# Three partial sums, 143 tiles, shorter VectorE work, and inverse roots on GpSimd in a mixture-of-experts block

**Trace summary.** One profiled execution on the slowest core, in us unless ns is written; L12 is line 12 of the kernel. 1 busy time (PEld: TensorE's weight loads), 2 busy tenths in 40 slices (PEclk: granted clock), 3 DMA queues, 4 the chain that ended last, 5 costly groups with the idle time before them and its releaser, 6 DMA issues.

```text
span 787.5 us, 13641 instructions
## 1 busy us (share of the span) xinstructions
PE 649.6 (82%) x3818; PEld 421.0 (53%) x3818; DVE 540.7 (69%) x1595; ACT 460.9 (59%) x933; POOL 397.0 (50%) x300
## 2 busy tenths in 40 slices
PE   5887999599998745353999999999999999997460
PEld 2444647375565544321666666666666666664240
DVE  3626697768798877642677777777777777770993
ACT  2777786447557524221677777776777667762242
POOL 0012214754746636666566666666666656664111
PEclk9989998879999956557999999999999999997555
DMA  7956854799622212443877777777777766754987
GB/s 247 422 238 103 171 95 67 216 314 347 177 87 103 97 65 82 144 144 112 191 140 110 114 110 112 113 113 112 110 108 112 112 107 104 111 56 78 350 153 105
DMA packets 111896, 115.28 MB, mean 146 GB/s; under 512 B 31730, under 2 KB 101506, under 8 KB 110162
## 3 DMA queue, kind: packets, MB, share of 16 engines
q0 software_dynamic: 35456, 50.35, 37.7%
q1 hardware_dynamic: 76370, 64.07, 27.3%
HBM read 55.07 MB, written 59.31 MB: 145 GB/s over the span
## 4 chain that ended last, share of the span: by engine, by line
PE 58%; DVE 19%; issue 6%; ACT 5%; DMA 4%; another core or an unknown queue 4%; SPq 2%; POOL 0%; POOLq 0%; DVEq 0%; ACTq 0%
PE PS L666 8%; PE PS L667 8%; PE PS L668 8%; PE PS L525 6%; PE PS L674 4%; PE PS L655 4%; PE PS L686 4%; PE PS L687 4%; PE PS L688 4%; PE PS L558 3%; PE PS L550 2%; DMA W<-w_dn 2%; DVE small L1061 2%; DVE W L1251 2%
## 5 line engine op out<-in xcount | busy, mean ns | idle before, releaser
L980 POOL DMA_INDIRECT sums<-arena x144 | 222.3, 1544 | 130.1 <-DMA sums<-arena 74.7
L954 POOL DMA_INDIRECT routed<-arena,small x128 | 144.4, 1128 | 93.2 <-DVE small L1202 48.7
L1373 DVE TENSOR_SCALAR arena<-PS,small 128x256 f32<-128x256 f32 x144 | 78.3, 544 | 105.0 <-ACT arena L913 75.8
L525 PE MATMUL PS<-arena 128*128 128x512 f32 x256 | 128.2, 643 | 8.6 <-ACT arena L740 8.3
L740 ACT ACTIVATE arena<-PS 128x512 f16<-128x512 f16 (+1 forms) x180 | 105.1, 590 | 49.7 <-PE PS L566 15.5
L913 ACT ACTIVATE arena<-PS,small 128x256 f32<-128x256 f32 x144 | 68.1, 473 | 111.2 <-PE PS L668 92.7
L666 PE MATMUL PS<-W,arena 128*128 x288 | 111.3, 387 | 0.0
L667 PE MATMUL PS<-W,arena 128*128 x288 | 111.1, 386 | 0.0
L668 PE MATMUL PS<-W,arena 128*128 x288 | 110.9, 385 | 0.0
L525 PEld LDWEIGHTS PS<-arena 128*128 128x128 f32 x256 | 50.2, 207 | 60.6 <-issue 58.2
L686 PE MATMUL PS<-W,arena 128*128 x288 | 78.8, 274 | 3.0 <-DVE arena L1363 2.3
(11 more groups left out here) (180 smaller groups left out, 1061.3 us busy)
## 6 DMA issues: line engine op xcount, KB each, us to landing
arena<-routed SPq DMA_DIRECT2D x144, 128.0 KB
W<-w_gu SPq DMA_DIRECT2D x8, 1024.0 KB, 23.4
W<-neg_mem POOLq DMA_DIRECT2D x16, 512.0 KB
sums<-zero SPq DMA_DIRECT2D x2, 4096.0 KB
W<-sums SPq DMA_DIRECT2D x16, 512.0 KB, 8.8
X<-x SPq DMA_DIRECT2D x8, 512.0 KB, 4.8
W<-w_dn SPq DMA_DIRECT2D x4, 1024.0 KB, 11.3
out<-X SPq DMA_DIRECT2D x8, 512.0 KB
```

The costliest lines, as they stand in the source:

```text
L525: last = mm(PS[:, 2 + c % 2, :], WcT[:, k, c * P:(c + 1) * P], xT[:, k, :], start=(k == 0), stop=(k == KT - 1))
L954: pool.indirect_dma_start(routed, bass.IndirectOffsetOnAxis(ap=idx, axis=0), rows[b][:, jk // TOPK, :], None).then_inc(rows_sent[lane], 16)
L980: pool.indirect_dma_start(sums[j % SUMS], bass.IndirectOffsetOnAxis(ap=dst[j % MU], axis=0), yb[u], None, compute_op=ALU.add).then_inc(y_s ...
L1373: L.send(v.tensor_scalar(up[j % 2], acc[:, FF:2 * FF], gu_hi, gu_lo, ALU.min, ALU.max))
```

**Timings so far.**

| what | value |
|---|---|
| time, median of 3 runs | 800.45 us (795.84 to 802.34) |
| the profiled execution's own time | 789.26 us |
| its span | 787.5 us |
| TensorE matmul busy | 649.6 us (82%) |
| VectorE busy | 540.7 us (69%) |
| ScalarE busy | 460.9 us (59%) |
| GpSimd busy | 397.0 us (50%) |
| mean DMA rate | 146 GB/s |
| chain that ended last | PE 58%, DVE 19%, issue 6%, ACT 5%, DMA 4% |

**Reference program.**

```python
x = x + _layernorm(_L0_attn_ref(_layernorm(x), ...))   # x: 16 x 256 tokens of 256; a gated scan along each sequence, 4 heads
x = x + _layernorm(_L0_ffn_ref(_layernorm(x), ...))

def _L0_ffn_ref(hidden_states, router_weight, ...):    # 16 experts, 4 of them for each token
    logits = x @ router_weight.T + router_bias
    top_val, top_idx = jax.lax.top_k(logits, TOP_K)
    top_val = jax.nn.softmax(top_val, axis=-1)
    router_scores = zeros_like(logits).at[arange(T)[:, None], top_idx].set(top_val)
    gate_up = einsum('th,ehd->etd', x, gate_up_proj) + gate_up_proj_bias[:, None, :]
    gate, up = gate_up[..., ::2], gate_up[..., 1::2]
    gate = minimum(gate, LIMIT); up = clip(up, -LIMIT, LIMIT)
    glu = gate * sigmoid(gate * ALPHA)
    out = einsum('etd,edh->eth', (up + 1.0) * glu, down_proj) + down_proj_bias[:, None, :]
    return (out * router_scores.T[:, :, None]).sum(axis=0)
```

**Change tried.**

- There are 143 tiles instead of 144.
- There are three sums in memory: the tiles before number 96 go to the three in turn, the later ones to the first two. The third is loaded on chip, one block at every second tile from tile 112 on, while the tiles still run. A tile's result has 12 buffers instead of 8.
- The inverse root takes 8 small operations instead of 11 (other starting value, one step of second and one of third order), in all places on VectorE. The routing's weights, indices and destinations take fewer and smaller operations (a softmax over 16 masked entries instead of a product and a sum over 4 x 16).
- In the last stage VectorE has one more operation for each block (the third sum with the biases), three of them ahead of the first pair of blocks; GpSimd works out the inverse roots for each pair in 15 operations, and then issues the pair's two stores.

The diff, cut to its core (`y_norm` loses its operations as `newton` does, and `slots` two casts; buffers and semaphores are left out):

```diff
-TILES = -(-(ZROWS + E * (P - 1)) // P)
+TILES = (ZROWS + E * (P - 1)) // P
 UN = 8
+YU = 12
...
-TURNS = -(-TILES // UN)
-TILES = TURNS * UN
...
-MAGIC = float(0x5F3759DF)
-SUMS = 2
+MAGIC = float(0x5F1FFFF9)
+ROOT_A, ROOT_B = 0.375 * 0.703952253, 0.375 * 0.703952253 * 2.38924456
+SUMS = 3
+SWITCH = 96
...
+        z3 = [cut(PART) for _ in range(NBLK - 3)]
+        z3 += [x2_own[:, :], W[:, PARTS_DN * PART:GU0 * PART], W[:, (SLOTS - 1) * PART:SLOTS * PART]]
...
+                g, spare_turn = divmod(j - SWITCH - MU, 2)
+                if j == SWITCH + MU:
+                    sp.wait_ge(low_done, PARTS)
+                    sp.wait_ge(lo_ready, NBLK)
+                    for i in range(SWITCH - YU, SWITCH):
+                        sp.wait_ge(y_sent[i % YU], 16 * (i // YU + 1))
+                if 0 <= g < NBLK and not spare_turn:
+                    sp.dma_start(z3[g].rearrange("p (u d) -> p u d", u=BT),
+                                 sums[2][BLK * g:BLK * (g + 1), :].rearrange("(u p) d -> p u d", p=P)).then_inc(z3_in, 16)
...
                 pool.wait_ge(y2_ready, j + 3)
-                if j >= SUMS:
-                    pool.wait_ge(y_sent[(j - SUMS) % UN], 16 * ((j - SUMS) // UN + 1))
-                pool.indirect_dma_start(sums[j % SUMS], bass.IndirectOffsetOnAxis(ap=dst[j % MU], axis=0),
+                last = j - (SUMS if j < SWITCH + 2 else 2)
+                if last >= 0:
+                    pool.wait_ge(y_sent[last % YU], 16 * (last // YU + 1))
+                pool.indirect_dma_start(sums[j % SUMS if j < SWITCH else j % 2], bass.IndirectOffsetOnAxis(ap=dst[j % MU], axis=0),
                                         yb[u], None, compute_op=ALU.add).then_inc(y_sent[u], 16)
...
+            def scales(p):
+                mv, o = mv4[p % 2], r4[p % 2]
+                a, b, y, x = [t[:, 0:2 * BT] for t in (na, nb_, ny, nv)]
+                pool.wait_ge(mv_ready, p + 1)
+                L(nc.gpsimd.tensor_scalar(x, mv[:, :, 1], LN_EPS, None, ALU.add))
+                L(nc.gpsimd.tensor_scalar(y.bitcast(i32), x.bitcast(i32), -0.5, MAGIC, ALU.mult, ALU.add))
+                if p >= 2:
+                    pool.wait_ge(yz_ready, 2 * p - 2)
+                L(nc.gpsimd.tensor_tensor(a, y, y, ALU.mult))
+                L(nc.gpsimd.tensor_tensor(b, a, x, ALU.mult))
+                L(nc.gpsimd.tensor_scalar(b, b, -ROOT_A, ROOT_B, ALU.mult, ALU.add))
+                L(nc.gpsimd.tensor_tensor(y, b, y, ALU.mult))
+                L(nc.gpsimd.tensor_tensor(a, y, y, ALU.mult))
+                L(nc.gpsimd.tensor_scalar(a, a, 64.0 / 9, None, ALU.mult))
+                L(nc.gpsimd.tensor_tensor(b, a, x, ALU.mult))
+                L(nc.gpsimd.tensor_scalar(a, b, -10.0 / 3, None, ALU.add))
+                L(nc.gpsimd.tensor_tensor(a, a, b, ALU.mult))
+                L(nc.gpsimd.tensor_scalar(a, a, 5.0, None, ALU.add))
+                L(nc.gpsimd.tensor_tensor(o, a, y, ALU.mult))
+                L(nc.gpsimd.tensor_tensor(b, mv[:, :, 0], o, ALU.mult))
+                nc.gpsimd.tensor_scalar(mr4[p % 2], b, -1.0, None, ALU.mult).then_inc(rz_ready, 1)
+
+            def send(g):
                 pool.wait_ge(yz_ready, g + 1)
                 pool.dma_start(out_v[:, BT * g:BT * (g + 1), :], z[g], accum_op=ALU.add).then_inc(out_sent, 16)
+
+            pool.wait_ge(x1_sent, 16 * NBLK)
+            for p in range(NBLK // 2):
+                scales(p)
+                for g in range(2 * p, 2 * p + 2):
+                    send(g)
...
             def newton(w, o, last=None):
 
                 a, b, y, s = na[:, 0:w], nb_[:, 0:w], ny[:, 0:w], nv[:, 0:w]
-                L(v.tensor_scalar(a.bitcast(i32), s.bitcast(i32), 1, None, ALU.logical_shift_right))
-                L(v.tensor_scalar(y.bitcast(i32), a.bitcast(i32), -1.0, MAGIC, ALU.mult, ALU.add))
-                for n in range(3):
-                    L(v.tensor_tensor(a, y, y, ALU.mult))
-                    L(v.scalar_tensor_tensor(b, a, -0.5, s, ALU.mult, ALU.mult))
-                    (last if last and n == 2 else L)(
-                        v.scalar_tensor_tensor(y if n < 2 else o, b, 1.5, y, ALU.add, ALU.mult))
+                L(v.tensor_scalar(y.bitcast(i32), s.bitcast(i32), -0.5, MAGIC, ALU.mult, ALU.add))
+                L(v.tensor_tensor(a, y, y, ALU.mult))
+                L(v.scalar_tensor_tensor(b, a, -ROOT_A, s, ALU.mult, ALU.mult))
+                L(v.scalar_tensor_tensor(y, b, ROOT_B, y, ALU.add, ALU.mult))
+                L(v.tensor_tensor(a, y, y, ALU.mult))
+                L(v.scalar_tensor_tensor(b, a, 64.0 / 9, s, ALU.mult, ALU.mult))
+                L(v.scalar_tensor_tensor(a, b, -10.0 / 3, b, ALU.add, ALU.mult))
+                (last or L)(v.scalar_tensor_tensor(o, a, 5.0, y, ALU.add, ALU.mult))
...
             def choose(t):
                 dve.wait_ge(log_mm, t + 1)
-                L(v.tensor_copy(logit, PS[:, 7, 0:BT * E].rearrange("p (j e) -> p j e", e=E)), True)
                 for j in range(BT):
                     last = v.max(top[:, j, :], logit[:, j, :])
                 L(last, True)
                 for j in range(BT):
                     last = v.max_index(topi[:, j, :], top[:, j, :], logit[:, j, :])
                 L(last)
-                v.tensor_tensor(wexp, top[:, :, 0:TOPK], top[:, :, 0:1].to_broadcast([P, BT, TOPK]),
-                                ALU.subtract).then_inc(wdiff, 1)
-                L(v.tensor_copy(topf, topi[:, :, 0:TOPK]))
+                v.tensor_tensor(wexp, logit, top[:, :, 0:1].to_broadcast([P, BT, E]), ALU.subtract).then_inc(wdiff, 1)
                 L(v.tensor_tensor(oh[:, :, :, :], K[:, C_IOTA:C_IOTA + E].unsqueeze(1).unsqueeze(1).to_broadcast(JK),
-                                  topf.unsqueeze(3).to_broadcast(JK), ALU.is_equal))
+                                  topi[:, :, 0:TOPK].unsqueeze(3).to_broadcast(JK), ALU.is_equal))
                 with nc.allow_low_precision("counts up to four are exact in bfloat16"):
                     v.tensor_reduce(chosen[:, :, :], oh[:, :, :, :].rearrange("p j k e -> p j e k"), AX,
                                     ALU.add).then_inc(chosen_ready, 1)
...
             def row_tails(t):
 
-                def product(src):
-                    return L.send(v.tensor_tensor(prod[:, :, :, :], oh[:, :, :, :], src.unsqueeze(3).to_broadcast(JK),
-                                                  ALU.mult))
-
-                def total(o):
-                    return L.send(v.tensor_reduce(o, prod[:, :, :, :].rearrange("p j k e -> p j e k"), AX, ALU.add))
-
                 Wb = Wd[:, ds(BT * t, BT), :]
+                tails = rows[t % 2][:, :, DIM:ROW].rearrange("p j (e two) -> p j e two", two=2)
+                v.tensor_scalar(tails[:, :, :, 0].bitcast(i32), dest.unsqueeze(2).to_broadcast([P, BT, E]),
+                                float(BLK * t), None, ALU.add)
                 dve.wait_ge(wexp_ready, t + 1)
-                m = L.send(v.tensor_reduce(wsum, wexp, AX, ALU.add))
-                tails = rows[t % 2][:, :, DIM:ROW].rearrange("p j (e two) -> p j e two", two=2)
-                L.send(v.tensor_copy(tails[:, :, :, 0].bitcast(i32), dest.unsqueeze(2).to_broadcast([P, BT, E])))
-                yield
-                L.wait(m)
-                m = L.send(v.reciprocal(wsum, wsum))
-                yield
-                L.wait(m)
-                L.send(v.tensor_scalar(dest, dest, float(BLK), None, ALU.add))
-                n = L.send(v.tensor_tensor(wexp, wexp, wsum.unsqueeze(2).to_broadcast([P, BT, TOPK]), ALU.mult))
-                yield
-                L.wait(n)
-                n = product(wexp)
-                yield
-                L.wait(n)
-                n = total(Wb)
-                yield
-                L.wait(n)
-
-                n = L.send(v.tensor_scalar(tails[:, :, :, 1], Wb, 0.5, None, ALU.mult))
-                yield
-                L.wait(n)
+                dve.wait_ge(chosen_ready, t + 1)
+                L(v.tensor_tensor(wexp, wexp, chosen[:, :, :], ALU.mult))
+                L(v.tensor_reduce(wsum, wexp, AX, ALU.add))
+                L(v.reciprocal(wsum, wsum))
+                L(v.tensor_tensor(Wb, wexp, wsum.unsqueeze(2).to_broadcast([P, BT, E]), ALU.mult))
+                L(v.tensor_scalar(tails[:, :, :, 1], Wb, 0.5, None, ALU.mult))
...
+            def first(g):
+                if g == 0:
+                    dve.wait_ge(z3_in, 16 * NBLK)
+                dve.wait_ge(bias_mm, g + 1)
+                v.scalar_tensor_tensor(z3[g], z3[g], y_inv, PS[:, 2 * (g % 3):2 * (g % 3) + 2, :].rearrange("p b x -> p (b x)"),
+                                       ALU.mult, ALU.add).then_inc(t_ready, 1)
+
             def total(g):
                 flat, flat2 = [a[g].rearrange("p u d -> p (u d)") for a in (z, z2)]
-                dve.wait_ge(z_in[g], 16)
-                dve.wait_ge(bias_mm, g + 1)
```

(140 more changed lines are left out.)

9 lines of the change are left out of this document (removed).

**Effect.** The edit cost 4.1% of the run time.

The changed kernel takes 830.06 us (median of 10 runs, 825.42 to 834.71), the kernel before 799.27 us (10 runs, 792.11 to 806.67). The ratio is 1.0406, with a 95% interval of 1.0359 to 1.0454: slower by 4%. The profiled execution took 828.19 us, its span is 826.4 us against 787.5 us. These spans differ by 38.9 us and the medians by 30.8, because the traced execution of the kernel before (789.26 us) was quicker than all of its 10 timed runs.

The account below looks back on a forecast made before the run. Bounds: VectorE's chain and TensorE in the first stage, TensorE in the tiles, VectorE's chain of four pairs in the last stage. 800.4 - 12 - 2.4 + 2 + 2 = 790 us, range 779 to 803.

Parts of the forecast that it names:

- the prediction had +2: Last stage: inverse roots leaving VectorE against GpSimd's 15 operations taking 3 to 6 us; net +2 us.
- the last statistics come only 1 us sooner: Last stage: roots leaving VectorE save 2.6 us a pair, but five additions between pairs leave only 1 us.
- The price of GpSimd's 15 operations: Last stage: GpSimd's inverse roots at 0.2 to 0.4 us an operation, 3 to 6 us where VectorE took 2.6.
- the rival: Last stage, in the strongest way to the other side: GpSimd's operations cost 0.6 us each, +8 us; slower by over 1%: 0.10.
- The first stage was forecast 12 us shorter: First stage: of about 3 us VectorE time saved a step, 7 us come through over seven steps, 5 us while draining.
- The late adds at the end: End of the tiles: loading the third sum makes DMA nearly full and the adds late, +2 us.
- the forecast 0.4: End of the tiles: loading the third sum, 4 MB, adds about 0.4 to a DMA share of 0.68 for 38 us.
- The tile saved: Tiles: one tile less, at about 42 tiles in 100 us, saves 2.4 us.
- The strongest way to the other side: Whole kernel: TensorE hides all but the drain's 5 us, adds 10 us late, GpSimd +8; near 811 us; slower by over 1%: 0.10.

**Why the prediction was wrong.**

It forecast 790 us, from 779 to 803; the kernel took 830.06 us. The main cause is the last stage, which grew by 28.5 us (from the first read of the sums to the end, 62.6 to 91.1 us) where the prediction had +2.

- The step that failed is "the last statistics come only 1 us sooner", with GpSimd's operations then added once, at the end. It took VectorE's operations between the pairs as if nothing in them could wait. But the new third-sum additions of blocks 5 and 6 stand ahead of the second pair's statistics and need bias products. The weights for these ScalarE copies only after it has normalized the first pair, and for that it needs GpSimd's roots. So the roots are paid in every turn of a closed chain, not once: VectorE waited 9.54 and 3.38 us between the first two pairs, whose normalizations start 24 us apart; with the same work in the open order, all weights copied out first, it is 11.7 us. With all weights copied out first the last stage fell to 70.4 us, with the roots back on VectorE to 73.3 us, with both to 66.6 us.
- The price of GpSimd's 15 operations, put at 0.2 to 0.4 us each or 3 to 6 us, rested on no row. It held in the last pair, where VectorE had nothing left to do (4.4 us), but each of the first three pairs took 8.1 to 8.2 us. The copies moved forward alone gave 20.7 of the 28.5 us back with the roots still on GpSimd, so the closed chain weighs more than the price. The sum of this stage was also loose: 4.5 us in the middle of that range, less VectorE's 2.6 and the 1 us sooner, is +1 and not +2; in the rival, 9 us less the same two is +5.4 and not +8. Neither changes the outcome.
- The first stage was forecast 12 us shorter. With GpSimd's scatter made to start later in both kernels, its last residual addition comes 8.9 us sooner (316.88 to 307.94 us; 6.0 us sooner than in the kernel before without that hold): the direction was right, the size at most three quarters. Only 3.6 us of it reach the tiles (ScalarE's activation for the seventh, 380.47 to 376.90 us); where they start the rest is lost, and why stays open. As the kernel stands, nothing is gained: in its trace that addition comes 6.3 us later than in the kernel before. GpSimd's scatter runs while TensorE does the last gate products of a step, and ScalarE's copy then waits some 5 to 12 us in one to three steps; in the changed kernel's profile 9.89 us, besides one wait of 3.33 us. The prediction never looked at the scatter. Put into the kernel before alone, the shorter work gave 807.15 against 803.32 us, so no gain. Holding back the scatter took the kernel with both repairs from 824.5 to 796.13 us.
- The late adds at the end, forecast at +2 us, measured +3.0 with the scatter held back in both kernels and +4.5 in the kernels as they stand. In the trace of the changed kernel the load of the third sum raised the DMA share from 0.67 to 0.86 (632 to 670 us), by half of the forecast 0.4 (the prediction's own figures, 4 MB in 38 us, give about 0.46), and GpSimd issued 14 adds there where the kernel before issued 16. This fits loads that hold back the adds, but no run takes the load out. The tile saved, forecast at -2.4 us, measured -2.4.
- The strongest way to the other side, as the prediction told it, ended at 811 us by three costs: TensorE hiding the gain, loads that hold back the adds by 10 us, and GpSimd's operations at 0.6 us each. The adds were late by 3.0 to 4.5 us, and the operations were paid in the wrong place of the sum: the way that came true, an order of four engines that closes on itself, was not among the rivals.
- Repaired in the last stage and with the scatter held back, the change is worth about 1%: ratio 0.9882 (0.9821 to 0.9943) to the kernel before, of which the hold alone, put into the kernel before, gave 0.9952 (0.9914 to 0.9989).

**What to carry to other kernels.**

When work moves to another engine, or a new operation is put ahead of an old one, follow what that operation needs back through every engine's program order until it ends in something long done; if it ends in a result of the turn before, the moved work is paid in every turn. Slack of one turn is lost by moving an operation one turn ahead, without any row of the profile growing. And when a stage gets shorter on one engine but its step does not, compare the number of instructions in equal windows (402 against 367 matmuls here) and look for one wait that is 10 us long where it was 1 or 2 us.

**What the runs showed of the hardware that was not expected.**

GpSimd's small operations took about five to six times as long while VectorE ran its large two-input additions. GpSimd's timeline in the changed kernel, first pair and last pair:

```profile
751.48 1.09 POOL L1001 TENSOR_SCALAR small<-small 128x8 f32<-128x8 f32 x1 [18.63 <-DVE small L1430]
752.66 1.26 POOL L1002 TENSOR_SCALAR small<-small 128x8 int32<-128x8 int32 x1
754.00 1.11 POOL L1005 TENSOR_TENSOR small<-small 128x8 f32<-128x8 f32 x1
755.19 0.20 POOL L1006 TENSOR_TENSOR small<-small 128x8 f32<-128x8 f32 x1
755.48 1.05 POOL L1007 TENSOR_SCALAR small<-small 128x8 f32<-128x8 f32 x1
...
808.53 0.23 POOL L1001 TENSOR_SCALAR small<-small 128x8 f32<-128x8 f32 x1
808.85 0.19 POOL L1002 TENSOR_SCALAR small<-small 128x8 int32<-128x8 int32 x1
809.13 0.20 POOL L1005 TENSOR_TENSOR small<-small 128x8 f32<-128x8 f32 x1
```

The four long ones stand beside four VectorE additions of 1.26 to 1.32 us from 751.21 to 756.47 us, and each is about as long as one of these; the operation at 755.19 us fell around the start of the last and took 0.20 us. The Trainium skill, "GPSIMD Engine Reference", section "Key points", says that GpSimd shares its on-chip memory interfaces with VectorE, with "contention with DVE instructions in a 2-port perf mode or with two SBUF inputs". By that rule, the trace agrees: these additions have two inputs from on-chip memory, and the same operations take 0.19 to 0.23 us when VectorE is idle.

A running scatter of GpSimd can go with a delay of TensorE's last products of a step, or of their signals, by some 5 to 12 us, though in the program neither waits directly for the other there: with all weights copied first and the roots on VectorE, three steps waited about 9.4 us each, and with the scatter also held back the same copies waited 0.95 to 1.07 us. Not every running scatter does it: in the kernel before, copies inside one waited 0.98 to 2.39 us. The path of it stays open.
